# Layers' instruction lists reordered, rotary table made per unit, two entry norms placed behind their items

## The chip, the cores and the metric

One Trainium2 chip, all 8 cores. Each core runs the same program on its own sequence of 512 rows. The metric is the device time in microseconds of the slowest core. Engines are named as in the profile: PE (TensorE), ACT (ScalarE), DVE (VectorE), POOL (GpSimd), SP (SyncE, which issues the DMAs).

## What is computed

A sequence of 512 x 128 goes through a memory layer with a layer norm, six layers of windowed attention plus a gated feed-forward part, two linear recurrences with a gated mix, and a mixture of eight experts. The change lies in the six layers:

```python
def attn_layer(x, Wqkv, qs, ksc, Wo):
    q, k, v = heads(shift_tokens(x) @ Wqkv)         # 16 heads of 64
    q, k = l2norm(q) * qs, l2norm(k) * ksc
    q = q * cos * scale + rotate_half(q) * sin * scale
    k = k * cos / scale + rotate_half(k) * sin / scale
    return local_attention(q, k, v) @ Wo            # windows of 32, own and previous
def ffn_layer(x, g, bln, W1, b1, W2, b2):
    a, gate = split(layernorm(x) * g + bln @ W1 + b1)
    return a * gelu(gate) @ W2 + b2
for l in range(6):
    x = attn_layer(x, ...) + x
    x = ffn_layer(shift_tokens(x), ...) + x
```

(Written short here; the layer norm acts on the shifted tokens.) Behind the last layer the original x is added, a layer norm and an RMS norm follow, and the first recurrence takes its candidates `tanh(tanh(xn @ Wi))` from the result.

## The kernel before, in words

Three stages follow each other, with a barrier of all engines between them: `stage_fsmn`, `stage_layers`, `stage_recurrence`. Layers treats 24 items: item i is unit i % 4 (128 rows) of layer i // 4. An item needs the end of the item four before it, since that is the same unit one layer earlier. Every engine has its own list of steps, a loop over s; a call such as `rotate(s, 1, 1)` treats item s minus the last argument, the lag. The order of work on an engine is therefore written out by hand, and semaphores tie the engines together. Several items are in flight at once.

One item on its way: `shift_unit` (DVE) makes the shifted input in two parts; `project_qk` 0 to 3 and `project_v` 0 and 1 (PE, L564) write two PSUM banks in turn; `square` (ACT, L785), `rotate` (DVE, L1062 and L1068), `squares` and `floors` (DVE, L1093, L1100) give the rotated parts and the norms; POOL adds the halves (`add`, L951), takes roots (`root`, L943) and scales k (`norm`, L960). `turn_qk` (PE, L594) and `copy_qk` (ACT) transpose. `scores` (PE), `maximum` (DVE, L1107), `offset` (DVE, L1118), `exponentials` (ACT, L821), `invert` (DVE, L1126), `normalise` (DVE and POOL, L504), `turn_p`, `copy_p`, `values`, `copy_o` and `output` (PE, L676) are the attention. `attended` (DVE, L1139 and L1143), `mean`, `centre`, `centred_square`, `variance`, `epsilon`, `ln_root` (POOL, L970), `diagonal` (DVE, L1166), `spread` (PE, L698), `scaling` and `affine` are the layer norm; `gates`, `ups`, `gelu`, `hidden` (DVE, L1184), `ffn_output` (PE, L727) and `ended` (DVE, L1193) the feed-forward part. `output` of an item waits for `ended` of the item before it, as both use one PSUM bank. `copy_v` (DVE, L1084) moves v out of the projection's banks, which frees them for the next item. `next_weights` splits the next layer's qkv weights, six blocks per layer on ACT and DVE. `GROUPS` says in which order the transposes and the up product share two PSUM banks, with PE's lags.

The rotary table (L930) is made by POOL, one instruction of 128x1024 per layer. `Entry` holds the norms ahead of the recurrence, 13 short steps for a unit; `entering(s, lag)` places those of units 0 and 1 in Layers' lists, and units 2 and 3 are treated within the recurrence. The b3 block (L1003 to L1016) prepares a bias of the experts on POOL, behind its loop.

## Time and profile before

| what | us |
|---|---|
| median of 3 runs (lowest, highest) | 1015.71 (1015.68, 1015.85) |
| the profiled execution | 1015.84 |
| its span on the slowest core (core 2); all cores | 1013.8; 1008.3 to 1013.8 |
| PE, DVE, ACT, POOL busy over the span | 837.4, 858.1, 663.4, 441.3 |
| first Layers instruction, first Recurrence instruction | 40.6, 615.6 |

The share of busy time mixes stages with different limits, so it is read per stage. PE's granted clock was 1.00 (its upper level, 2.4 GHz) through the windows of the four items below and 0.50 (1.2 GHz) in the recurrence. Times in rows are microseconds from the span's start. In a timeline a row gives start, duration, engine, line and operands; in brackets, how long the engine had been idle and which instruction ended that.

### The profile page before, as it was taken

What the parts mean: (1) busy time and instruction counts of PE and PEld (TensorE: products, weight loads), DVE (VectorE), ACT (ScalarE), POOL (GpSimd) and SP (SyncE); (2) the same over time, 40 slices, a digit from 0 to 9 for tenths busy, and PEclk for the clock granted to TensorE, in tenths of its full rate; (3) what the DMA queues carried; (4) which work ended last, traced back from release to release, by engine and by line L of the source; (5) the groups of instructions that cost most, each with busy time, mean ns of one, the idle gap of its engine ahead of it and who ended that gap; (6) DMA issues with size and microseconds to landing.
All of it is one profiled execution on the core that took longest, in us unless ns stands there. A gap on an engine that the chain in (4) does not pass through costs nothing. (4 is left out here: it accounts for less than half of the span.)

```text
span 1013.8 us, 37535 instructions; the slowest of 8 cores (1008.3 to 1013.8 us)
## 1 busy us (share of the span) xinstructions
PE 837.4 (83%) x14665; PEld 666.3 (66%) x14714; DVE 858.1 (85%) x3410; ACT 663.4 (65%) x2474; POOL 441.3 (44%) x366
## 2 busy tenths in 40 slices
PE   7368999998999999999998855788788877787686
PEld 3246777777777777777777744666666666666553
DVE  7277999899899899889988325999999999999775
ACT  1137988998889899899988712554555555555333
POOL 0258878887788877878868202000000000000103
PEclk9679999999999999999999975555555555555589
DMA  4202022010210202112020001000000000000000
GB/s 113 74 11 79 13 65 79 13 56 13 90 56 12 80 12 63 36 61 56 12 76 21 1 1 29 5 4 5 4 4 4 5 4 4 5 4 4 2 1 10
DMA packets 16544, 30.07 MB, mean 30 GB/s; under 512 B 4056, under 2 KB 7408, under 8 KB 16368
## 3 DMA queue, kind: packets, MB, share of 16 engines
q1 hardware_dynamic: 16368, 27.68, 9.5%
q8 instruction: 116, 1.90, 0.8%
q14 instruction: 60, 0.49, 0.2%
HBM read 21.12 MB, written 0.26 MB: 21 GB/s over the span
## 5 line engine op out<-in xcount | busy, mean ns | idle before, releaser
L1783 DVE TENSOR_SCALAR sb_rec_scaled_w<-sb_keep_lru_w,sb_rec_state 128x128 f32<-128x128 f32 x1024 | 246.3, 281 | 1.6
L943 POOL TENSOR_TENSOR sb_lay_rn<-sb_lay_floor,sb_keep_power 128x8 f32<-128x8 f32 x96 | 165.9, 1728 | 76.3 <-DVE sb_lay_floor L1100 72.7
L821 ACT ACTIVATE sb_lay_prob<-ps_lay_bankS,sb_lay_nmax,sb_lay_rn 128x128 f32<-128x128 f32 x384 | 170.6, 473 | 7.7 <-DVE sb_lay_nmax L1118 7.6
L1829 DVE TENSOR_TENSOR_SCAN sb_rec_state<-sb_rec_factor,sb_rec_state 128x2 f32<-128x2 f32 x1024 | 143.6, 160 | 13.6 <-ACT sb_rec_factor L1689 5.7
L564 PE MATMUL ps_lay_bankA<-sb_keep_wqkv,sb_lay_xs 128*128 128x512 f32 x432 | 134.4, 429 | 20.1 <-DVE sb_keep_wqkv L1022 13.2
L951 POOL TENSOR_TENSOR sb_lay_rot<-sb_lay_rot,sb_lay_rotb 128x512 f32<-128x512 f32 x96 | 121.9, 1270 | 11.7 <-DVE sb_lay_rotb L1068 10.7
L1476 PE MATMUL ps_keep_a0even<-sb_rec_factor,sb_rec_scaled_w 128*32 128x1 f32 x2040 | 72.8, 202 | 29.2 <-ACT sb_rec_factor L1689 6.8
L564 PEld LDWEIGHTS ps_lay_bankA<-sb_keep_wqkv,sb_lay_xs 128*128 128x128 f32 x432 | 74.6, 195 | 33.7 <-issue 13.5
L1476 PE MATMUL ps_keep_a0odd<-sb_rec_factor,sb_rec_scaled_w 128*32 128x1 f32 x2048 | 73.0, 202 | 26.0 <-DVE sb_rec_scaled_w L1783 4.8
L1689 ACT ACTIVATE sb_rec_factor<-ps_keep_a0even 128x1 f32<-128x1 f32 x256 | 43.8, 171 | 75.7 <-PE ps_keep_a0even L1476 75.3
L1689 ACT ACTIVATE sb_rec_factor<-ps_keep_a0odd 128x1 f32<-128x1 f32 x256 | 43.8, 171 | 71.2 <-PE ps_keep_a0odd L1476 71.1
L1476 PEld LDWEIGHTS ps_keep_a0even<-sb_rec_factor,sb_rec_scaled_w 128*32 128x32 f32 x2040 | 51.9, 142 | 52.0 <-DVE sb_rec_scaled_w L1783 30.0
L821 ACT ACTIVATION_READ_ACCUMULATOR sb_lay_prob<-ps_lay_bankS,sb_lay_nmax,sb_lay_rn 128x1 f32 x384 | 84.6, 220 | 0.0
L1476 PEld LDWEIGHTS ps_keep_a0odd<-sb_rec_factor,sb_rec_scaled_w 128*32 128x32 f32 x2048 | 52.1, 141 | 48.4 <-DVE sb_rec_scaled_w L1783 33.3
L1759 POOL TENSOR_TENSOR sb_rec_base<-sb_keep_x,sb_keep_xn 128x256 f32<-128x256 f32 x2 | 1.7, 837 | 175.1 <-DVE sb_rec_state L1829 175.1
L1476 PE MATMUL ps_rec_a1odd<-sb_rec_factor,sb_rec_scaled_w 128*32 128x1 f32 x2048 | 72.3, 201 | 4.7 <-ACT sb_rec_factor L1689 4.3
L1093 DVE TENSOR_REDUCE sb_lay_ss<-sb_lay_sq 128x8 f32<-128x512 f32 x96 | 64.9, 676 | 10.5 <-ACT sb_lay_sq L785 10.5
L1476 PE MATMUL ps_rec_a1even<-sb_rec_factor,sb_rec_scaled_w 128*32 128x1 f32 x2040 | 72.2, 201 | 0.8 <-ACT sb_rec_factor L1689 0.5
L1107 DVE TENSOR_REDUCE sb_lay_smax<-ps_lay_bankS 128x8 f32<-128x1024 f32 x48 | 58.5, 1219 | 16.1 <-PE ps_lay_bankS L643 14.4
L176 POOL TENSOR_TENSOR sb_rec_in_rstd<-sb_rec_in_var,sb_keep_power 128x1 f32<-128x1 f32 x4 | 2.2, 550 | 159.9 <-DVE sb_rec_in_var L172 159.9
L785 ACT ACTIVATE sb_lay_sq<-ps_lay_bankA 128x512 f32<-128x512 f32 x96 | 59.9, 626 | 17.7 <-PE ps_lay_bankA L564 15.7
L1068 DVE TENSOR_TENSOR sb_lay_rotb<-ps_lay_bankA,sb_lay_tab 128x256 f32<-128x256 f32 x192 | 71.2, 411 | 0.0
(351 smaller groups left out, 2171.2 us busy)
## 6 DMA issues: line engine op xcount, KB each, us to landing
sb_keep_wraw<-att_wqkv SPq DMA_DIRECT2D x36, 256.0 KB, 5.9
sb_lay_vmix<-sb_lay_vtok SPq DMA_DIRECT2D x48, 128.0 KB, 2.3
sb_lay_wo<-att_wo SPq DMA_DIRECT2D x6, 512.0 KB, 4.6
sb_lay_w<-ffn_w SPq DMA_DIRECT2D x6, 384.0 KB, 4.7
sb_keep_wraw<-moe_w SPq DMA_DIRECT2D x6, 256.0 KB, 4.3
sb_lay_w<-ffn_w SPq DMA_DIRECT2D x6, 192.0 KB, 4.0
sb_lay_scale<-att_scale SPq DMA_DIRECT2D x6, 128.0 KB, 5.2
sb_keep_lru_w<-lru_w SPq DMA_DIRECT2D x1, 576.0 KB, 6.2
```

What stands on the lines that cost most here:

```text
L564: last = pe.matmul(bank[:, :], xs[a][:, i % 2, :], wqkv[c][:, j, :], start=(n == 0), stop=(n == 2))
L785: act.activation(sq[:, j % 2, :], bankA[j % 2][:, :], ACT.Square).then_inc(sq_done, 1)
L821: last = act.activation(prob[:, place, :], bankS[:, q % 2, k * P:(k + 1) * P], ACT.Exp, bias=nmax[:, place:place + 1], scale=rn[:, i % 2, ...
L943: pool.tensor_tensor(rn[:, i % 2, j, :], floor[:, i % 2, j, :], keep["power"][:, 0:1].broadcast_to([P, HB]), ALU.pow).then_inc(rn_done, 1)
L951: pool.tensor_tensor(rot[:, i % 2, j, :], rot[:, i % 2, j, :], rotb[:, j % 2, :], ALU.add).then_inc(added, 1)
L1068: last = dve.tensor_tensor(rotb[:, j % 2, :].rearrange("p (h e) -> p h e", e=DH)[:, :, a:a + H2], part[:, :, c:c + H2], sin, ALU.mult)
L1093: dve.tensor_reduce(ss[:, i % 2, j, :], sq[:, j % 2, :].rearrange("p (h e) -> p h e", e=DH), AX.X, ALU.add).then_inc(ss_done, 1)
L1107: dve.tensor_reduce(smax[:, g * 2 * HQ:(g + 1) * 2 * HQ], bankS[:, :, :].rearrange("p b (h e) -> p (b h) e", e=P), AX.X, ALU.max, negate=T ...
L1476: last = pe.matmul(out[m:m + COLS, :], weights[:, m:m + COLS], src, start=start, stop=stop, skip_group_check=True)
L1689: act.activation(factor[n][:, 1, t:t + 1], column(n, t), ACT.Sigmoid, scale=-1.0).then_inc(kept_scaled[n], 1)
L1783: dve.tensor_scalar(scaled_w[n][:, t % 2, :], w[:, W_HF[n], :], v[n][:, t:t + 1], None, ALU.mult).then_inc(kept_scaled[n], 1)
L1829: dve.tensor_tensor_scan(state[n][:, BEFORE:TO, t + 1], factor[n][:, :, t], state[n][:, V:TO + 1, t], 0.0, ALU.mult, ALU.add).then_inc(v_d ...
```

## The change

All four lists of Layers get another order and other lags (`LAST_LAG` and `GROUPS` follow). The table is made for one unit per item (`table_of(s, lag)`, 128x256), and DVE's first `rotate` of every item waits for it; before, the first of a layer did. The b3 block moves from behind POOL's loop to the start of step 8. The entry norms of units 0 and 1, which stood at lags 10 to 13, stand at lags 5 to 11: on each engine the steps of unit u come in the pass that follows item 20 + u. No computation is added or left out. Below are the new lists in full (the old ones stand in the code above); the body of `b3_parts` is that of the old block, word for word.

```diff
@@ -362,7 +362,7 @@
-    LAST_LAG = 13
+    LAST_LAG = 11
@@ -461,9 +461,9 @@
-        GROUPS = [("t", 3, 7), ("p", 2, 8), ("p", 3, 8), ("t", 0, 6),
-                  ("u", 0, 9), ("t", 1, 6), ("t", 2, 6), ("p", 0, 7),
-                  ("p", 1, 7)]
+        GROUPS = [("t", 3, 6), ("p", 2, 7), ("p", 3, 7), ("t", 0, 5),
+                  ("u", 0, 8), ("t", 1, 5), ("t", 2, 5), ("p", 0, 6),
+                  ("p", 1, 6)]
@@ -517,7 +517,7 @@
-                need(sp, tab_done, l - 1)
+                need(sp, tab_done, (l - 1) * UNITS)
@@ -728,50 +728,50 @@
             for s in steps():
+                variance(s, 8)
+                turn_qk(s, 3, 6)
+                turn_p(s, 2, 7)
+                values(s, 0, 7)
+                project_qk(s, 2, 5)
+                spread(s, 8)
+                turn_p(s, 3, 7)
+                u = entering(s, 9)
+                if u is not None:
+                    entry.pe_spread(pe, 2 * u)
+                project_qk(s, 3, 5)
+                scores(s, 1, 6)
+                turn_qk(s, 0, 5)
+                gates(s, 8)
+                ups(s, 8)
+                values(s, 1, 7)
+                turn_qk(s, 1, 5)
+                project_v(s, 0, 5)
+                ffn_output(s, 8)
+                u = entering(s, 9)
                 if u is not None:
                     entry.pe_variance(pe, 2 * u + 1)
+                project_v(s, 1, 5)
+                output(s, 7)
+                turn_qk(s, 2, 5)
+                project_qk(s, 0, 4)
+                u = entering(s, 9)
                 if u is not None:
                     entry.pe_spread(pe, 2 * u + 1)
+                project_qk(s, 1, 4)
+                mean(s, 7)
+                u = entering(s, 9)
                 if u is not None:
                     entry.pe_candidate(pe, u)
+                turn_p(s, 0, 6)
+                u = entering(s, 8)
                 if u is not None:
                     pe.wait_ge(v_out, NV * ITEMS)
                     entry.pe_deviation(pe, u)
+                scores(s, 0, 5)
+                turn_p(s, 1, 6)
+                u = entering(s, 8)
                 if u is not None:
                     entry.pe_variance(pe, 2 * u)
@@ -879,56 +879,59 @@
             for s in steps():
+                exponentials(s, 1, 6)
+                square(s, 2, 5)
+                copy_p(s, 2, 7)
+                u = entering(s, 9)
+                if u is not None:
+                    entry.act_copy(act, u)
+                copy_o(s, 0, 7)
+                affine(s, 8)
+                copy_p(s, 3, 7)
+                gelu(s, 0, 8)
+                gelu(s, 1, 8)
+                u = entering(s, 9)
+                if u is not None:
+                    entry.act_square_x(act, u)
+                copy_qk(s, 0, 5)
+                gelu(s, 2, 8)
                 u = entering(s, 10)
                 if u is not None:
                     entry.act_tanh_tanh(act, u)
+                square(s, 3, 5)
+                copy_o(s, 1, 7)
+                exponentials(s, 2, 6)
+                exponentials(s, 3, 6)
+                copy_qk(s, 1, 5)
+                copy_qk(s, 2, 5)
+                next_weights(s, (2, 3), 5)
+                u = entering(s, 9)
                 if u is not None:
                     entry.act_tanh(act, u)
+                square(s, 0, 4)
+                next_weights(s, (4, 5), 5)
+                square(s, 1, 4)
+                next_weights(s, (0, 1), 4)
+                centred_square(s, 7)
+                u = entering(s, 8)
+                if u is not None:
+                    entry.act_square(act, u)
+                copy_p(s, 0, 6)
+                copy_p(s, 1, 6)
+                copy_qk(s, 3, 5)
+                exponentials(s, 0, 5)
-            def table_of(l):
+            def table_of(s, lag):
+                i = item(s, lag)
+                if i is None:
+                    return
+                l, u = divmod(i, UNITS)
                 pool.wait_ge(scale_in, 16 * (l + 1))
-                need(pool, rot_sin, (l - 1) * UNITS * NQK)
-                pool.tensor_tensor(tab[:, l % 2, :, :, :, :].rearrange("p k a b e -> p k (a b e)"), table[:, :, :],
+                need(pool, rot_sin, (i - 2 * UNITS + 1) * NQK)
+                pool.tensor_tensor(tab[:, l % 2, u, :, :, :].rearrange("p a b e -> p (a b e)"), table[:, u, :], scale[:, l % 2, :],
+                                   ALU.mult).then_inc(tab_done, 1)
@@ -959,6 +962,24 @@
+            def b3_parts():
...
@@ -974,46 +995,29 @@
             pool.wait_ge(keep["table_in"], 16)
-            table_of(0)
             for s in steps():
+                if s == 8:
+                    b3_parts()
+                ln_root(s, 10)
                 add(s, 0, 7)
+                add(s, 1, 7)
                 root(s, 0, 7)
+                table_of(s, 6)
+                u = entering(s, 11)
                 if u is not None:
                     entry.pool_root(pool, 2 * u)
+                add(s, 2, 7)
                 root(s, 1, 7)
+                u = entering(s, 11)
                 if u is not None:
                     entry.pool_root(pool, 2 * u + 1)
+                root(s, 2, 7)
                 norm(s, 2, 7)
-                    table_of((s - 7) // UNITS + 1)
+                add(s, 3, 7)
+                root(s, 3, 7)
+                norm(s, 3, 7)
+                normalise(s, 2, 8)
+                normalise(s, 3, 8)
@@ -1050,8 +1054,8 @@
-                if u == 0 and j == 0:
-                    dve.wait_ge(tab_done, l + 1)
+                if j == 0:
+                    dve.wait_ge(tab_done, i + 1)
@@ -1206,64 +1210,64 @@
             for s in steps():
+                copy_v(s, 0, 2)
+                copy_v(s, 1, 2)
+                u = entering(s, 5)
                 if u is not None:
                     dve.wait_ge(x_ffn, ITEMS - UNITS + u + 1)
                     entry.dve_total(dve, u)
+                floors(s, 3, 2)
+                attended(s, 4)
+                u = entering(s, 6)
                 if u is not None:
                     entry.dve_normed(dve, u)
+                normalise(s, 0, 3)
+                normalise(s, 1, 3)
+                invert(s, 1, 3)
+                centre(s, 4)
+                rotate(s, 0, 1)
+                maximum(s, 0, 2)
+                epsilon(s, 4)
+                u = entering(s, 5)
                 if u is not None:
                     entry.dve_floor(dve, 2 * u)
+                offset(s, 0, 2)
+                next_weights(s, (2, 3), 2)
+                rotate(s, 1, 1)
+                diagonal(s, 4)
+                u = entering(s, 5)
+                if u is not None:
+                    entry.dve_diag(dve, 2 * u)
+                squares(s, 0, 1)
+                scaling(s, 4)
+                squares(s, 1, 1)
+                floors(s, 0, 1)
+                next_weights(s, (0, 1), 1)
+                next_weights(s, (4, 5), 2)
+                rotate(s, 2, 1)
+                u = entering(s, 5)
+                if u is not None:
+                    entry.dve_scale(dve, u)
+                floors(s, 1, 1)
+                maximum(s, 1, 2)
+                squares(s, 2, 1)
+                floors(s, 2, 1)
+                hidden(s, 0, 4)
+                hidden(s, 1, 4)
+                offset(s, 1, 2)
+                hidden(s, 2, 4)
+                rotate(s, 3, 1)
+                squares(s, 3, 1)
+                ended(s, 4)
+                u = entering(s, 5)
+                if u is not None:
+                    entry.dve_floor(dve, 2 * u + 1)
                 invert(s, 0, 2)
+                u = entering(s, 5)
+                if u is not None:
+                    entry.dve_diag(dve, 2 * u + 1)
                 if s - 0:
                     shift_unit(s, 0)
```

## Rows read from the trace of the kernel before

**Rows 1.** Stage windows: header, then the four items of one layer.

```profile
core 2: us, PE busy (x) PEld busy (x) DVE busy (x) ACT busy (x) POOL busy (x), PEclk, DMA share, GB/s
231.57:252.18 20.61, 19.01 (x188) 15.72 (x190) 18.79 (x46) 18.42 (x54) 16.52 (x13) 1.00 0.07 16
252.18:273.40 21.22, 19.94 (x224) 16.68 (x226) 18.62 (x46) 18.44 (x54) 16.50 (x13) 1.00 0.29 95
273.40:295.46 22.06, 20.08 (x223) 16.57 (x226) 20.41 (x50) 20.41 (x58) 18.23 (x14) 1.00 0.06 13
295.46:317.06 21.60, 20.55 (x228) 16.73 (x228) 20.11 (x49) 19.47 (x56) 17.67 (x14) 1.00 0.23 66
```

**Rows 2.** Waits of TensorE in the same layer: us, times, longest.

```profile
PE ps_lay_bankW L676 <- DVE sb_keep_x L1193: 2.6, 3, 0.9
PE ps_lay_bankW L698 <- DVE sb_lay_diag L1166: 1.4, 4, 0.4
PE ps_lay_bankW L727 <- DVE sb_lay_h L1184: 1.2, 2, 1.0
```

**Rows 3.** Timeline, VectorE, ends of items 0, 20 and 23.

```profile
124.48 0.34 DVE L1193 SCALAR_TENSOR_TENSOR sb_keep_x<-ps_lay_bankW,sb_lay_vec,sb_lay_xa 128x128 f32<-128x128 f32 x1
551.99 0.34 DVE L1193 SCALAR_TENSOR_TENSOR sb_keep_x<-ps_lay_bankW,sb_lay_vec,sb_lay_xa 128x128 f32<-128x128 f32 x1
597.33 0.35 DVE L1193 SCALAR_TENSOR_TENSOR sb_keep_x<-ps_lay_bankW,sb_lay_vec,sb_lay_xa 128x128 f32<-128x128 f32 x1 [0.66 <-PE ps_lay_bankW L727]
```

**Rows 4.** Groups of instructions by line, 60 to 560 us, VectorE.

```profile
L1100 DVE TENSOR_SCALAR sb_lay_floor<-sb_lay_ss 128x8 f32<-128x8 f32 x94 | 36.7, 390 | 0.8
L1118 DVE TENSOR_TENSOR sb_lay_nmax<-sb_lay_smax,sb_lay_rn 128x8 f32<-128x8 f32 x46 | 20.2, 440 | 0.0
L1166 DVE TENSOR_SCALAR sb_lay_diag<-sb_keep_ident,sb_lay_rstd 128x128 f32<-128x128 f32 x21 | 16.6, 791 | 0.0
```

**Rows 5.** Timeline, VectorE and GpSimd: short instructions held or free.

```profile
328.47 0.17 DVE L1100 TENSOR_SCALAR sb_lay_floor<-sb_lay_ss 128x8 f32<-128x8 f32 x1
332.29 1.27 POOL L951 TENSOR_TENSOR sb_lay_rot<-sb_lay_rot,sb_lay_rotb 128x512 f32<-128x512 f32 x1
332.39 1.20 DVE L1100 TENSOR_SCALAR sb_lay_floor<-sb_lay_ss 128x8 f32<-128x8 f32 x1
590.60 0.29 DVE L1166 TENSOR_SCALAR sb_lay_diag<-sb_keep_ident,sb_lay_rstd 128x128 f32<-128x128 f32 x1 [0.66 <-POOL sb_lay_rstd L970]
```

**Rows 6.** Timeline, GpSimd root beside VectorE's normalise.

```profile
319.30 2.01 POOL L943 TENSOR_TENSOR sb_lay_rn<-sb_lay_floor,sb_keep_power 128x8 f32<-128x8 f32 x1 [3.45 <-DVE sb_lay_floor L1100]
320.55 0.69 DVE L504 TENSOR_TENSOR sb_lay_prob<-sb_lay_prob,sb_lay_rsum 128x512 f32<-128x512 f32 x1
```

**Rows 7.** Timeline, TensorE and VectorE: the ring around output.

```profile
317.54 2.02 PE L676 MATMUL ps_lay_bankW<-sb_lay_oT,sb_lay_wo 128*128 128x128 f32 x16 [0.89 <-DVE sb_keep_x L1193]
323.63 1.22 DVE L1107 TENSOR_REDUCE sb_lay_smax<-ps_lay_bankS 128x8 f32<-128x1024 f32 x1
337.14 0.63 DVE L1084 COPY sb_lay_vtok<-ps_lay_bankA 128x512 f32<-128x512 f32 x1
337.70 0.34 DVE L1193 SCALAR_TENSOR_TENSOR sb_keep_x<-ps_lay_bankW,sb_lay_vec,sb_lay_xa 128x128 f32<-128x128 f32 x1
```

**Rows 8.** Timeline, end of Layers and start of Recurrence.

```profile
609.93 0.29 POOL L1003 CAST sb_keep_b3part<-sb_keep_b 128x128 bf16<-128x128 f32 x1
612.37 2.90 POOL L1016 TENSOR_TENSOR sb_keep_b3pick<-sb_keep_b3part,sb_keep_own 128x128 bf16<-128x128 bf16 x8
615.58 0.98 POOL L1750 MEMSET sb_rec_factor<- 128x512 f32 x2 [0.32 <-POOLq L369]
```

**Rows 9.** Timeline, GpSimd, between items 0 and 1; a table row.

```profile
72.01 1.27 POOL L951 TENSOR_TENSOR sb_lay_rot<-sb_lay_rot,sb_lay_rotb 128x512 f32<-128x512 f32 x1 [0.56 <-DVE sb_lay_rotb L1068]
76.20 1.65 POOL L943 TENSOR_TENSOR sb_lay_rn<-sb_lay_floor,sb_keep_power 128x8 f32<-128x8 f32 x1 [2.92 <-DVE sb_lay_floor L1100]
123.23 2.37 POOL L930 TENSOR_TENSOR sb_lay_tab<-sb_keep_table,sb_lay_scale 128x1024 f32<-128x1024 f32 x1
```

More of the change, by code:

```diff
@@ L757, in _ @@
                     entry.pe_deviation(pe, u)
-                ffn_output(s, 9)
-                u = entering(s, 12)
+                scores(s, 0, 5)
+                turn_p(s, 1, 6)
+                u = entering(s, 8)
                 if u is not None:
                     entry.pe_variance(pe, 2 * u)
-                project_v(s, 1, 6)
-                turn_qk(s, 1, 6)
-                output(s, 8)
-                turn_qk(s, 2, 6)
-                project_qk(s, 0, 5)
-                project_qk(s, 1, 5)
-                turn_p(s, 0, 7)
-                mean(s, 8)
-                scores(s, 0, 6)
-                turn_p(s, 1, 7)
-                u = entering(s, 12)
-                if u is not None:
-                    entry.pe_spread(pe, 2 * u)
         @block.scalar
@@ L976, in _ @@
             pool.wait_ge(keep["table_in"], 16)
-            table_of(0)
             for s in steps():
-                root(s, 3, 8)
-                add(s, 3, 8)
-                norm(s, 3, 8)
+                if s == 8:
+                    b3_parts()
+                ln_root(s, 10)
                 add(s, 0, 7)
-                normalise(s, 2, 9)
-                ln_root(s, 10)
-                normalise(s, 3, 9)
+                add(s, 1, 7)
                 root(s, 0, 7)
-                add(s, 1, 7)
-                u = entering(s, 13)
+                table_of(s, 6)
@@ L989, in _ @@
+                u = entering(s, 11)
                 if u is not None:
                     entry.pool_root(pool, 2 * u)
+                add(s, 2, 7)
                 root(s, 1, 7)
-                add(s, 2, 7)
-                root(s, 2, 7)
-                u = entering(s, 13)
+                u = entering(s, 11)
                 if u is not None:
                     entry.pool_root(pool, 2 * u + 1)
+                root(s, 2, 7)
                 norm(s, 2, 7)
-                if item(s, 7) is not None and (s - 7) % UNITS == UNITS - 1 and s - 7 + 1 < ITEMS:
-                    table_of((s - 7) // UNITS + 1)
@@ L1009, in _ @@
-            pool.tensor_tensor(b3part[:, 2, :], b3rest[:, :], b3part[:, 1, :], ALU.subtract).then_inc(b3_done, 1)
-            pool.wait_ge(b3_done, 5)
-            for n, i in enumerate(PARTS_ROW):
-                if n:
-                    pool.tensor_copy(b3part[i:i + 32, 0, :], b3part[i:i + 32, n, :]).then_inc(b3_done, 1)
-            pool.wait_ge(b3_done, 7)
-            for e in range(E):
-                pool.tensor_tensor(keep["b3pick"][:, e, :], b3part[:, 0, :], keep["own"][:, e:e + 1].broadcast_to([P, P]), ALU.mult).then_inc(b3_done, 1)
+                add(s, 3, 7)
@@ L1250, in _ @@
+                hidden(s, 1, 4)
[7 more added lines that the diff above has]
+                    entry.dve_floor(dve, 2 * u + 1)
                 invert(s, 0, 2)
-                copy_v(s, 0, 1)
-                ended(s, 4)
-                copy_v(s, 1, 1)
+                u = entering(s, 5)
+                if u is not None:
+                    entry.dve_diag(dve, 2 * u + 1)
@@ L1254, in _ @@
                 if s - 0:
                     shift_unit(s, 0)
-                floors(s, 3, 1)
-                normalise(s, 0, 2)
-                attended(s, 3)
-                normalise(s, 1, 2)
-                centre(s, 3)
-                u = entering(s, 10)
-                if u is not None:
-                    entry.dve_diag(dve, 2 * u)
-                rotate(s, 0, 0)
-                maximum(s, 0, 1)
-                invert(s, 1, 2)
 def stage_recurrence(nc, ins, keep):
```

113 lines of the change are left out of this document (16 added, 97 removed).

## The prediction

> **What bounds the kernel.** I read the slices and the timeline ends first: Layers runs from about 41 us to 597.68 us, then 17.9 us pass until the first instruction of Recurrence at 615.58 [rows 3, 8]. Recurrence and the experts behind it (400 us) are not touched, so everything is decided in Layers and in that gap.
>
> Inside Layers the views to read are the windows of one layer and the waits. The four items of a layer take 20.61, 21.22, 22.06 and 21.60 us, 85.49 together [rows 1]; item 20 ends 427.51 us after item 0 [rows 3], 5.00 times that, so the period is steady from item 0 to item 20. In those 85.49 us TensorE is busy 79.58, VectorE 77.93, ScalarE 76.74, GpSimd 68.92 (sums of the four lines) [rows 1]. No engine is full, and TensorE is nearest. Its waits name what holds it: 2.6 us for the end of the item before (L1193) ahead of the output product, 1.4 us for the diagonal (L1166), 1.2 us for the hidden values (L1184), 5.2 us in all [rows 2]. All three releasers are VectorE. So the present period is a ring: output product starts at 317.54, VectorE's `maximum(0)` at 323.63, then VectorE works almost without a gap to `ended` at 337.70, which releases the next output product [rows 7]; 6.1 + 14.1 us and a little latency are the 20.6 us of that item. TensorE alone would need 85.49 - 5.2 = 80.3 us per layer.
>
> VectorE's part of the ring is longer than its work. A 128x8 floor takes 0.17 us free and 1.20 us when it starts 0.10 us after a 1.27 us GpSimd add; both end at the same time (333.59 and 333.56) [rows 5]. The groups give the size: 94 floors at 390 ns for 172 free, 46 offsets at 440 ns (same width, 0.17 taken as free), 21 diagonals at 791 ns for 0.29 free [rows 4, 5], that is 20.5 + 12.4 + 10.5 = 43 us over 500 us, 1.8 us per item.
>
> **Part 1, the steady order.** The same instructions run; only their places change. In the new VectorE list the stretch from `maximum(0)` to `ended` no longer holds `invert(1)`, `invert(0)` and `copy_v(0)`: the copy's 337.14 to 337.70 is 0.56 us [rows 7], the two short ones some 0.2 us together as an estimate from the floor's size [rows 5]. If the port waits vanish too, the ring is 20.64 - 1.8 - 0.8 = 18.0 us; if all of them stay, 19.8 us. Both are below or at TensorE's own 20.1 us per item (80.3 / 4), so the ring stops deciding and TensorE's work does. TensorE's side of the ring (output, turns, two projections, mean, scores) has the same members as before.
>
> I followed the new lists by hand for the next late wait. (a) `ended` now stands behind `rotate(3)` and `squares(3)`, but TensorE has `values(1)`, `turn_qk(1)`, both `project_v` and `ffn_output` between the up product and output, so it should arrive about as the second `project_v` ends. (b) The diagonal follows `rotate(1)`; GpSimd's list goes from `ln_root` straight to `add(0)`, so I expect it still to be held by an add for about 0.5 us, as its 791 for 290 ns now [rows 4, 5], but `turn_p(2)`, `values(0)` and `project_qk(2)` stand ahead of the spread on TensorE and cover it. (c) `scores(1)` needs the exponentials of `scores(0)`; `variance` now stands ahead of `turn_qk(3)`. That second ring has nearly no slack. (d) Six weight splits per layer: four of them (lag 2) fall into one step. For (c) and (d) I leave 1.4 us per layer of waits; the ends are none and all 5.2 us [rows 2]. Taken: 5.2 - 1.4 = 3.8 us per layer, times 5.0 layers [rows 3] = 19 us, ends 0 and 26 us.
>
> **Part 2, the tail.** Now the norms of units 0 and 1 follow item 23's end one after the other, then GpSimd's b3 block (609.93 to 612.37 + 2.90 = 615.27), and the next stage starts at 615.58, 0.3 us later [rows 8]. In the new lists every step of unit 1's norm stands ahead of item 23's `ended` on VectorE, TensorE and GpSimd, and its last tanh behind item 23's gelu, beside the last product. What is left behind 597.68 is the 0.3 us: 615.58 - 597.68 - 0.3 = 17.6 us gone. What is late next is item 23 itself. The norms' work moves into the drain (551.99 to 597.33 for three items [rows 3]), where engines mostly wait; but `pe_deviation` of unit 1 waits for unit 0's tanh behind item 23's exponentials, and item 22's variance is queued behind it, and each short norm step sits in a list between steps of the items. I charge 2.5 us; ends 0 and 9 us (half of the present 17.9 us gap, one unit's norm wholly shown).
>
> **Part 3, b3 and the table.** The b3 block (5.34 us [rows 8]) now comes at step 8 of GpSimd's list, ahead of item 1's first add. There GpSimd idles 0.56 and 2.92 us now [rows 9]; root, adds and norm of item 1 stand behind it, and item 1's turn and scores wait for them. 5.34 - 3.48 = 1.9 us is the upper end, 0 the lower; I take 1.0, since only the fill's chain is hit once. The table is made per unit: the whole is 2.37 us [rows 9], a quarter at least 0.6 us by length; four make up to 0.5 us more per layer on an engine that is busy 68.92 of 85.49 us [rows 1]: nothing. Its new wait heads VectorE's `rotate(0)` with the whole list queued behind it, but the unit's table is made one item ahead. If that cover were gone it would cost up to 0.6 us per item. SP's wait for the scales only changes units of count.
>
> **Sum.** The profiled execution took 1015.84 us with a span of 1013.8; the median of the runs is 1015.71, so I subtract 0.1. 1015.7 - 19 - 17.6 + 2.5 + 1.0 = 982.6, rounded 982.5 us.
>
> **Rivals.** *A, the waits only move:* TensorE keeps its 5.2 us per layer, as waits for exponentials, hidden values or splits, and Part 1 gives 0 (to 1.5 us per layer): 1015.7 - 17.6 + 3.5 = 1001.6, down to 994. For it: the second ring has no slack; against it: TensorE's named waits are all for VectorE [rows 2], which gets shorter. *B, the entry norms show:* Part 1 as forecast, but one unit's norm lengthens the drain by the 9 us end: 989. *C, slower, GpSimd comes late:* `root(3)` now waits for `floors(3)` behind two copies of the next step, and `norm(3)`, two normalises and `ln_root` queue behind it, so the diagonal and TensorE's spread come late. It decides once the new waits exceed the present 1.3 us per item by more than (17.6 - 3.5) / 20 = 0.7 us; at 1.8 us more it gives 1015.7 - 14.1 + 20 x 1.8 = 1038. Against it: GpSimd has 16.6 us free per layer [rows 1]. *D, the port also closes under roots:* the new order puts both VectorE normalises beside GpSimd's `root(3)`. Held for up to a root's 1.65 us [rows 9] less what the ring can spare, 1 us per item as an estimate: 1015.7 - 14.1 + 20 = 1022. The rows against it: a VectorE normalise that starts at 320.55, inside a root that runs from 319.30 for 2.01 us, takes 0.69 us and so isn't held to the root's end at 321.31; the root is longer than another's 1.65 us [rows 6, 9]. The Trainium skill ("SBUF — State Buffer", Who interferes with whom) states that whoever takes the shared pair first keeps it for the whole instruction and the other fully blocks. By that rule a two-input root would block a two-input normalise and rival D would hold; the trace agrees for the add, which held a floor to its end, and not for the root. *E, nothing changes:* the gap is hidden anyway; no row speaks for it, since no engine works for Recurrence in it.
>
> **Chances.** Forecast with Part 1 between 1.5 and 5.2 us per layer (975 to 995): 0.66. A: 0.20. B: 0.08. C: 0.03. D: 0.02. E: 0.01. The range reaches from TensorE without any wait and no costs (1015.7 - 26 - 17.6 = 972) to rival A's upper value, 1001.5. A measurement of this kernel tells 0.2% (2 us) from no change: faster 0.94, same 0.01, slower 0.05.
>
> **What would show it.** Part 1: distance between ends of items 0 and 20 about 408 us, TensorE's waits per layer near 1.4 us, L1100 and L1118 near 0.17 to 0.25 us on average; wrong if waits of TensorE for exponentials or hidden values take the place. Part 2: first instruction of Recurrence 0.3 us after item 23's end, drain 45.3 + 2.5 us. Part 3: item 0 ends within 2 us of 124.5. The prediction fails most likely if the written order holds a ring that I did not see.

## The result, and the profile after

The changed kernel takes 1001.7 us (median of four executions) against 1015.8; the ratio is 0.985, 95% interval 0.984 to 0.987. The gain is 14 us where I forecast 33, and the time lies 0.2 us above the upper end of the range (972 to 1001.5), which I had taken from rival A. (One of the four took 1021.7 us with one die at a lower granted clock, the others 1000.2 to 1001.9; ratios leave out such executions, of which this study has a few more.) The profiled execution took 1001.56 us with a span of 999.8 on core 6; the cores reach from 993.3 to 999.8.

First the timeline of VectorE and GpSimd: ends of items 0, 20 and 23, and the first instruction of Recurrence.

```profile
129.49 0.35 DVE L1197 SCALAR_TENSOR_TENSOR sb_keep_x<-ps_lay_bankW,sb_lay_vec,sb_lay_xa 128x128 f32<-128x128 f32 x1
554.82 0.35 DVE L1197 SCALAR_TENSOR_TENSOR sb_keep_x<-ps_lay_bankW,sb_lay_vec,sb_lay_xa 128x128 f32<-128x128 f32 x1
600.42 0.35 DVE L1197 SCALAR_TENSOR_TENSOR sb_keep_x<-ps_lay_bankW,sb_lay_vec,sb_lay_xa 128x128 f32<-128x128 f32 x1 [1.29 <-PE ps_lay_bankW L727]
601.06 0.53 POOL L1754 MEMSET sb_rec_factor<- 128x512 f32 x1 [7.84 <-POOLq L369]
```

Against [rows 3, 8] this splits the span. Until item 0's end: 124.48 to 129.49, 5.0 us lost (0.5 of them before TensorE's first projection, which starts at 53.37 for 52.83). Items 0 to 20: 427.5 to 425.3, only 2.2 us gained. Items 20 to 23: 45.3 to 45.6, 0.3 lost. Item 23's end to Recurrence: 17.9 to 0.3, 17.6 gained. Together 14.5; the span fell by 14.0 and Recurrence with the experts took 398.7 for 398.2 us.

The windows of one layer's four items, to be set beside [rows 1]:

```profile
core 6: us, PE busy (x) PEld busy (x) DVE busy (x) ACT busy (x) POOL busy (x), PEclk, DMA share, GB/s
236.17:257.02 20.85, 19.62 (x192) 15.97 (x191) 19.20 (x46) 18.62 (x54) 17.08 (x15) 1.00 0.06 15
257.02:278.35 21.33, 20.41 (x227) 16.55 (x226) 19.07 (x47) 18.55 (x54) 16.99 (x15) 1.00 0.32 94
278.35:299.53 21.18, 20.41 (x227) 16.67 (x226) 19.57 (x48) 19.43 (x56) 16.83 (x15) 1.00 0.06 14
299.53:321.20 21.67, 20.59 (x227) 16.57 (x226) 20.64 (x50) 20.42 (x58) 17.68 (x15) 1.00 0.22 66
```

The layer takes 85.03 us for 85.49. The waits of TensorE in it, largest first (there are seven kinds, 4.0 us together; these are the first two):

```profile
PE ps_lay_bankA L564 <- DVE sb_lay_vtok L1088: 1.7, 3, 0.8
PE ps_lay_bankA L564 <- issue: 0.6, 1, 0.6
```

None of the three waits of [rows 2] is left. A new one leads: `project_qk(0)` waits for `copy_v`. The other five are short ones for the normalised probabilities (1.2 us) and for `copy_p` (0.5). The timeline at the end of an item tells why; first VectorE, then GpSimd, then TensorE:

```profile
321.20 0.35 DVE L1197 SCALAR_TENSOR_TENSOR sb_keep_x<-ps_lay_bankW,sb_lay_vec,sb_lay_xa 128x128 f32<-128x128 f32 x1
321.46 0.19 DVE L1130 RECIPROCAL sb_lay_rsum<-sb_lay_psum 128x8 f32<-128x8 f32 x1
321.58 1.88 DVE L1047 CAST sb_lay_xs<-sb_keep_x 64x128 fp32r<-64x128 f32 x2
323.50 0.61 DVE L1050 TENSOR_TENSOR sb_lay_xs<-sb_keep_x,sb_lay_xs 64x128 fp32r<-64x128 f32 x2
324.14 1.29 DVE L1088 COPY sb_lay_vtok<-ps_lay_bankA 128x512 f32<-128x512 f32 x2
...
321.11 1.04 POOL L963 TENSOR_TENSOR sb_lay_rot<-sb_lay_rot,sb_lay_rn 128x512 f32<-128x512 f32 x1
322.11 1.27 POOL L954 TENSOR_TENSOR sb_lay_rot<-sb_lay_rot,sb_lay_rotb 128x512 f32<-128x512 f32 x1
...
323.55 0.60 PE L594 MATMUL ps_keep_a0even<-sb_keep_ident,sb_lay_rot 128*128 128x128 f32 x4
324.98 0.70 PE L564 MATMUL ps_lay_bankA<-sb_keep_wqkv,sb_lay_xs 128*128 128x512 f32 x2 [0.82 <-DVE sb_lay_vtok L1088]
```

The shift's two casts are held by GpSimd's `norm(2)` and `add(3)`: they end at 323.46, the add at 323.38. (I call it a hold, or a port wait, when an instruction of VectorE lasts until a GpSimd operation beside it has ended, as the floor of [rows 5] does.) Behind them stand the subtraction and then the copies of v, and `project_qk(0)` needs both. The groups of VectorE's instructions between 60 and 560 us, to be set beside [rows 4], show where the port waits are:

```profile
L1047 DVE CAST sb_lay_xs<-sb_keep_x 64x128 fp32r<-64x128 f32 x46 | 35.7, 775 | 0.7
L1104 DVE TENSOR_SCALAR sb_lay_floor<-sb_lay_ss 128x8 f32<-128x8 f32 x96 | 25.2, 263 | 1.5
L1170 DVE TENSOR_SCALAR sb_lay_diag<-sb_keep_ident,sb_lay_rstd 128x128 f32<-128x128 f32 x21 | 11.5, 548 | 0.0
L1122 DVE TENSOR_TENSOR sb_lay_nmax<-sb_lay_smax,sb_lay_rn 128x8 f32<-128x8 f32 x46 | 7.7, 167 | 0.1
```

The cast had this row before:

```profile
L1043 DVE CAST sb_lay_xs<-sb_keep_x 64x128 fp32r<-64x128 f32 x46 | 10.6, 231 | 0.7
```

With the free durations of the forecast, floors lose 96 x 0.09 = 9 us (20.5 before), offsets nothing (12.4), diagonals 21 x 0.26 = 5.4 (10.5), and the casts 35.7 - 10.6 = 25 us more than before. So 39 us of hold are there again where 43 were; they stand in front of another reader.

### The profile page after: what moved, and what is told of

Read it like the earlier page. It is cut to its first block and busy times, and to the rows that moved or that the text cites. A ratio compares the mean times of both kernels' runs of the same rounds, so it can differ in the third digit from the quotient of the medians.

```text
span 999.8 us, 37615 instructions; the slowest of 8 cores (993.3 to 999.8 us)
## 1 busy us (share of the span) xinstructions
PE 843.4 (84%) x14714; PEld 666.1 (67%) x14714; DVE 861.7 (86%) x3410; ACT 665.5 (67%) x2474; POOL 439.6 (44%) x384
## 5 line engine op out<-in xcount | busy, mean ns | idle before, releaser
L946 POOL TENSOR_TENSOR sb_lay_rn<-sb_lay_floor,sb_keep_power 128x8 f32<-128x8 f32 x96 | 161.2, 1688 | 69.4 <-DVE sb_lay_floor L1104 69.2
L564 PEld LDWEIGHTS ps_lay_bankA<-sb_keep_wqkv,sb_lay_xs 128*128 128x128 f32 x432 | 74.5, 195 | 54.8 <-issue 20.5
L1693 ACT ACTIVATE sb_rec_factor<-ps_keep_a0even 128x1 f32<-128x1 f32 x256 | 43.8, 171 | 75.2 <-PE ps_keep_a0even L1480 74.8
L821 ACT ACTIVATION_READ_ACCUMULATOR sb_lay_prob<-ps_lay_bankS,sb_lay_nmax,sb_lay_rn 128x1 f32 x384 | 81.7, 213 | 0.0
L1066 DVE TENSOR_TENSOR sb_lay_rot<-ps_lay_bankA,sb_lay_tab 128x512 f32<-128x512 f32 x96 | 65.8, 685 | 13.4 <-ACT sb_lay_sq L785 12.5
L1480 PE MATMUL ps_rec_a1odd<-sb_rec_factor,sb_rec_scaled_w 128*32 128x1 f32 x2048 | 72.4, 201 | 4.7 <-ACT sb_rec_factor L1693 4.3
L1111 DVE TENSOR_REDUCE sb_lay_smax<-ps_lay_bankS 128x8 f32<-128x1024 f32 x48 | 58.6, 1220 | 20.5 <-PE ps_lay_bankS L643 17.7
L1480 PE MATMUL ps_rec_a1even<-sb_rec_factor,sb_rec_scaled_w 128*32 128x1 f32 x2040 | 72.3, 201 | 0.8 <-ACT sb_rec_factor L1693 0.5
```

Source lines behind the costliest of these rows:

```text
L564: last = pe.matmul(bank[:, :], xs[a][:, i % 2, :], wqkv[c][:, j, :], start=(n == 0), stop=(n == 2))
L821: last = act.activation(prob[:, place, :], bankS[:, q % 2, k * P:(k + 1) * P], ACT.Exp, bias=nmax[:, place:place + 1], scale=rn[:, i % 2, ...
L946: pool.tensor_tensor(rn[:, i % 2, j, :], floor[:, i % 2, j, :], keep["power"][:, 0:1].broadcast_to([P, HB]), ALU.pow).then_inc(rn_done, 1)
L1066: dve.tensor_tensor(rot[:, i % 2, j, :].rearrange("p (h e) -> p h e", e=DH), part, cos, ALU.mult).then_inc(rot_cos, 1)
L1111: dve.tensor_reduce(smax[:, g * 2 * HQ:(g + 1) * 2 * HQ], bankS[:, :, :].rearrange("p b (h e) -> p (b h) e", e=P), AX.X, ALU.max, negate=T ...
L1480: last = pe.matmul(out[m:m + COLS, :], weights[:, m:m + COLS], src, start=start, stop=stop, skip_group_check=True)
```

## The experiments

**Theory T1:** the casts held by GpSimd, with `copy_v` behind them, lie on the way from an item's end to `project_qk(0)` and set the period. **T2:** TensorE's order sets it, and a wait that is removed comes back at the next step. For the fill, **F1:** the b3 block costs it; **F2:** the new order does.

### e3: copy_v ahead of the shift

```diff
-                copy_v(s, 0, 2)          # head of VectorE's list
-                copy_v(s, 1, 2)
...
                 invert(s, 0, 2)
+                copy_v(s, 0, 1)
+                copy_v(s, 1, 1)
...
                     shift_unit(s, 0)
```

> The changed kernel with the two copies of v (copy_v) moved on VectorE from behind the shift to between invert(0) and the shift, as the kernel before had them. What is asked: whether it is copy_v standing behind the held casts, or the held casts alone, that project_qk(0) waits for. Theory T1: project_qk(0) needs both; copy_v then ends near 1.3 us after ended, the casts are held until GpSimd's add(3) ends (2.2 us after ended) and the subtraction ends 2.8 us after it, where now copy_v(0) ends 3.6 us after it: a gain of 0.3 to 0.8 us an item, 6 to 16 us in all, so 986 to 996 us. Rival T2 (TensorE's order sets the period): 1000 us or more. If the order of these two alone was the fault, the period falls to 81 and the time to 983.

Measured: 980.1 us, ratio 0.964 (0.963 to 0.966), 20.22 us an item instead of 21.27. VectorE, GpSimd and TensorE at the same place:

```profile
311.17 0.35 DVE L1197 SCALAR_TENSOR_TENSOR sb_keep_x<-ps_lay_bankW,sb_lay_vec,sb_lay_xa 128x128 f32<-128x128 f32 x1
311.44 0.19 DVE L1130 RECIPROCAL sb_lay_rsum<-sb_lay_psum 128x8 f32<-128x8 f32 x1
311.55 1.24 DVE L1088 COPY sb_lay_vtok<-ps_lay_bankA 128x512 f32<-128x512 f32 x2
312.70 0.70 DVE L1047 CAST sb_lay_xs<-sb_keep_x 64x128 fp32r<-64x128 f32 x2
313.44 0.61 DVE L1050 TENSOR_TENSOR sb_lay_xs<-sb_keep_x,sb_lay_xs 64x128 fp32r<-64x128 f32 x2
...
310.80 1.04 POOL L963 TENSOR_TENSOR sb_lay_rot<-sb_lay_rot,sb_lay_rn 128x512 f32<-128x512 f32 x1
311.80 1.27 POOL L954 TENSOR_TENSOR sb_lay_rot<-sb_lay_rot,sb_lay_rotb 128x512 f32<-128x512 f32 x1
...
313.53 0.60 PE L594 MATMUL ps_keep_a0even<-sb_keep_ident,sb_lay_rot 128*128 128x128 f32 x4
314.10 1.65 PE L564 MATMUL ps_lay_bankA<-sb_keep_wqkv,sb_lay_xs 128*128 128x512 f32 x6
```

The copies read PSUM and take their free 1.24 us while `norm(2)` and `add(3)` run; the casts come when the add is nearly done. `project_qk(0)` starts 2.93 us after `ended` instead of 3.78 and no longer waits. Of TensorE's waits in the layer 0.7 us remain. The gain is beyond the 6 to 16 us that I gave T1: this item takes 19.54 us for 20.84, 0.85 us less up to `project_qk(0)` and 0.45 less behind it. In that second part TensorE's waits for VectorE's normalised probabilities (1.0 us a layer) are gone too.

### e5: most of the holding work left out, the order kept

```diff
-                pool.tensor_tensor(rot[:, i % 2, j, :], rot[:, i % 2, j, :], rotb[:, j % 2, :], ALU.add).then_inc(added, 1)
+                w = 64 if j == 3 else BANK      # add(3) on 64 of 512 columns
+                pool.tensor_tensor(rot[:, i % 2, j, 0:w], rot[:, i % 2, j, 0:w], rotb[:, j % 2, 0:w], ALU.add).then_inc(added, 1)
...
+                h = 1 if j == 2 else HB         # norm(2) on one head of 8
```

> The changed kernel with most of norm(2) and add(3) left out on GpSimd: both work on the first 64 of their 512 columns, so the keys of those heads are wrong, and nothing else differs. Theory T1 (the hold of VectorE by these two, then copy_v, in front of project_qk(0)): cast and subtraction fall from 2.53 us to about 1.1, the ring to 19.8 us an item, and TensorE's own work decides as it does with copy_v ahead of the shift, 20.2 us an item: time about 980 us (977 to 984). If instead it was the order of copy_v and shift alone that cost, whatever GpSimd does: the period stays above 21 and the time above 996.

Measured (without 448 of the 512 columns of these two operations, so with wrong results): 974.3 us, below my 977 to 984; ratio 0.959 (0.958 to 0.960); casts 0.47 us a pair, 20.17 us an item. So it isn't the order of copy and shift by itself: with the hold gone the changed kernel's order is as good as e3's. The 6 us beyond e3 are the fill's (below) and 1 us of the steady stretch. GpSimd is also busy for some 1.7 us less per item here, which alone could have helped; but e3 reaches the same period with GpSimd's list untouched, and in the changed kernel's layer TensorE waits only 0.2 us for GpSimd.

### e4 and e10: a longer hold

```diff
                 norm(s, 2, 7)
+                spare(s, 7)              # one more 128x512 multiplication
                 add(s, 3, 7)
```

> The changed kernel with one more GpSimd multiplication of 128x512 floats (into a buffer that nobody reads, 1.04 us as norm(2) takes) between norm(2) and add(3) in each step: the hold on VectorE's casts becomes longer by that, while GpSimd's busy time goes from 69 to 73 of 85 us a layer. Theory T1: the casts last 2.6 to 2.9 us, the period grows by 0.8 to 1.05 us an item, 17 to 22 us in all, so 1019 to 1024 us. Rival T2: the casts are longer as well, but the wait has slack, and the time stays below 1005.

Measured for e4: 1018.2 us, ratio 1.0035 (1.000 to 1.007), 22.00 us an item, 0.73 more than the changed kernel. VectorE:

```profile
329.42 1.65 DVE L1056 CAST sb_lay_xs<-sb_keep_x 64x128 fp32r<-64x128 f32 x2
331.11 1.58 DVE L1059 TENSOR_TENSOR sb_lay_xs<-sb_keep_x,sb_lay_xs 64x128 fp32r<-64x128 f32 x2
```

The casts are no longer than before, which I had wrong; the subtraction is now held too. Both together last 329.42 to 332.69, 3.27 us, against 321.58 to 324.11, 2.53 us, in the changed kernel: 0.74 us more hold, 0.73 us more per item. The longer hold is paid in full.

> The kernel with copy_v ahead of the shift (980.1 us, 20.22 us an item) with the same additional multiplication of 1.04 us between norm(2) and add(3) on GpSimd that made the changed kernel 0.75 us an item slower. What is asked: how much slack the repaired order has. In its trace the subtraction ends in the same moment as turn_qk(2), which stands ahead of project_qk(0) on TensorE, so there is next to none: cast and subtraction end 0.7 to 1.0 us later, and the period grows by that, to 20.9 to 21.2 us an item, 994 to 1000 us. If the copies still cover it (the step's slack is a microsecond or more): 980 to 983 us.

Measured for e10 (e3 with the same multiplication): 998.0 us, ratio 0.981 (0.976 to 0.985), 21.01 us an item, 0.79 more than e3. TensorE's largest wait in a layer:

```profile
PE ps_lay_bankA L566 <- DVE sb_lay_xs L1059: 3.3, 4, 1.0
```

So e3 has next to no slack at this place: the way through VectorE and TensorE's own work meet at about 20.2 us.

### e2: GpSimd's root first

```diff
+                root(s, 3, 7)            # GpSimd, ahead of norm(2), add(3)
                 norm(s, 2, 7)
                 add(s, 3, 7)
-                root(s, 3, 7)
...
                 ended(s, 4)
+                floors(s, 3, 1)          # VectorE; was floors(s, 3, 2)
```

> The changed kernel with root(3) placed ahead of norm(2) and add(3) on GpSimd, and the floor that root(3) needs placed right behind the step ended on VectorE. What is asked: what holds the period of a layer at 85.0 us. Theory T1: the shift's two casts (0.46 us when free) take 1.60 to 1.88 us beside GpSimd's norm(2) and add(3), and copy_v and project_qk(0) stand behind them, so this wait of 1.3 us lies in the ring of every item; TensorE can use 0.8 us of it (its wait for copy_v), VectorE perhaps all. The casts should show 0.46 to 0.6, the period 80.5 to 82 us, and the time 983 us (978 to 987). Rival T2: TensorE's order and its own work set the period and the wait turns up at the next step: casts short as well, but a period above 84.5 and a time of 999 or more.

Measured: 1019.2 us, ratio 1.003 (1.002 to 1.004), 21.94 us an item. The casts are free, and yet it is slower than the changed kernel by 17.5 us. VectorE, then GpSimd:

```profile
328.47 0.42 DVE L1047 CAST sb_lay_xs<-sb_keep_x 64x128 fp32r<-64x128 f32 x2
...
331.21 2.41 DVE L1147 COPY sb_lay_xs<-sb_lay_xa 64x128 f32<-64x128 f32 x2
...
330.12 1.04 POOL L963 TENSOR_TENSOR sb_lay_rot<-sb_lay_rot,sb_lay_rn 128x512 f32<-128x512 f32 x1
331.12 1.28 POOL L954 TENSOR_TENSOR sb_lay_rot<-sb_lay_rot,sb_lay_rotb 128x512 f32<-128x512 f32 x1
332.48 1.04 POOL L963 TENSOR_TENSOR sb_lay_rot<-sb_lay_rot,sb_lay_rn 128x512 f32<-128x512 f32 x1
```

The hold went 2.7 us further down the list, to the two copies of `attended` (0.47 us free, 2.41 here), and the late `norm(2)` now holds `turn_qk(2)`:

```profile
PE ps_lay_bankW L684 <- DVE sb_lay_xs L1147: 1.6, 4, 0.4
PE ps_keep_a0even L594 <- POOL sb_lay_rot L963: 1.4, 2, 0.7
PE ps_keep_a0odd L594 <- POOL sb_lay_rot L963: 1.4, 2, 0.7
```

This is T2's picture and it is against my forecast for T1: freeing the named instruction is not enough, the hold must fall on instructions that don't take the port.

### e8: the table a layer at a time

```diff
+                if u:
+                    return               # table_of: once a layer, 128x1024
```

> The changed kernel with the rotary table made a layer at a time again (one operation of 2.37 us at each layer's first item instead of four of 0.73 us), at the same place of GpSimd's list: Part 3's table edit undone alone. If the edit is worth nothing in the steady stretch, as 1.64 us once a layer on GpSimd does not reach the wait that decides, the time stays within 2 us of 1001.7. If the long operation pushes norm(2) and add(3) of the first item later against the shift (they end then 1.6 us later, the hold is longer by up to that), each layer's first step becomes 0.7 to 1.6 us longer, 4 to 8 us in all: 1005 to 1010.

Measured: 1005.4 us, ratio 0.988 (0.983 to 0.993), 3.7 us more than the changed kernel. Its items 1 to 4 take 21.89, 20.61, 21.13 and 22.37 us, 86.00 a layer for 85.03; from item 0 to item 20 it loses 3.2 us. So the table edit isn't free of effect, as I had it. The place is not the one that I expected: the first item of a layer is 0.2 us longer, the fourth 1.2 us, with its casts held for less time than in the changed kernel. GpSimd and VectorE within that fourth item:

```profile
209.45 2.35 POOL L935 TENSOR_TENSOR sb_lay_tab<-sb_keep_table,sb_lay_scale 128x1024 f32<-128x1024 f32 x1
209.76 2.06 DVE L1106 TENSOR_SCALAR sb_lay_floor<-sb_lay_ss 128x8 f32<-128x8 f32 x1
```

The whole table holds a floor to its own end (211.80 and 211.82), 2.06 us for 0.16 to 0.17 free. In the changed kernel the quarter of 0.73 us holds the same floor for 0.44 us. It is the same hold again, at a third place.

### e1, e7, e11: the b3 block

```diff
-                if s == 8:
+                if s == 31:
                     b3_parts()
```

> The changed kernel with the block that splits b3 moved on GpSimd's list from the step of item 1's first add to step 31, in the drain. What is asked: where the 5 us of the fill went (item 0 ended at 129.49 us after the change, 124.48 before). Theory F1, the block itself: it stands 5.3 us long in front of item 1's first add (77.45 us instead of 72.01), so without it item 0 ends near 124.5 and the time falls by about 5, to 996.7 us. Rival F2, the new order of the lists: already the second step of the fill takes 21.2 us where the old order took 18.0 us with little work on any engine, so item 0 still ends at 128 to 129 and the time stays within 1.5 us of 1001.7. In both the drain must hide the block: Recurrence starts 0.3 us after the last item as it does now.

Measured for e1: ratio 0.995 (0.991 to 0.999); the four lowest runs are 1006.0 to 1007.4 us, so it is slower than the changed kernel by some 5 us. The fill didn't shrink: from TensorE's first projection to item 0's end 75.4 to 76.3 us on the eight cores, and 72.7 to 76.2 in the changed kernel. The block lies in GpSimd's slack there, and F1 falls. In the drain it is not hidden: items 20 to 23 take 48.9 to 50.9 us on the eight cores instead of 44.6 to 45.6, in the mean 5.0 us more, nearly the block's whole 5.3.

> The kernel before, with nothing changed but the block that splits b3, taken from behind GpSimd's loop into step 8, ahead of the same items' work as in the changed kernel: one part of the change alone. Theory F2 (the block costs nothing in the fill, as its removal gave nothing back): item 0 ends where it did, the 5.65 us between the block's start and Recurrence's first instruction go, and the time is 1010.2 us (1009.5 to 1011). Theory F1 (it costs its own length in the fill): 1015 to 1016.

Measured for e7 (the kernel before, block ahead of step 8): 1016.8 us, ratio 1.002 (0.999 to 1.005). Against my words the block stood there ahead of item 0's own root and norm; the fill went from 71.1 to 72.3 us up to 75.0 to 76.3. The tail (item 23's end to Recurrence) went only from 17.9 to 15.7 us (599.73 + 0.35 to 615.80), since in the kernel before the last norm's tanh ran beside the block until 613.0, and only the block's last 2.2 us stood alone.

> The kernel before with the b3 block in step 8 behind root(3), add(3) and norm(3) of item 0, as the changed kernel has it, and not ahead of them as the last trial had (there item 0's end came 4 us later and the tail 2 us sooner, and nothing was gained). If the 4 us were the block standing ahead of item 0's own root and norm, the fill is now 71.7 to 73 us from the first projection to item 0's end, the tail stays 16.1 us, and the time is 1013 to 1014.5. If the block costs its length wherever it stands in the fill of the old order: 1016 to 1018.

Measured for e11: five cores have 72.4 to 73.0 us of fill, a cost of 0.8 us (the other three, with a mean clock of 0.775 to 0.792 for 0.796 to 0.802, have 74.5 to 75.5), and 15.5 to 15.8 us of tail. The lowest runs are 1014.5 and 1014.6 us, where I had forecast 1013 to 1014.5; the ratio is 1.001 (0.999 to 1.003), so a gain of 1 to 2 us isn't settled by the times. By the rows the block alone takes 2.2 us off the old order's tail and costs its fill 0.8.

### e6: the entry norms two steps later

```diff
-    LAST_LAG = 11
+    LAST_LAG = 13
-                u = entering(s, 9)       # and 2 more for every other lag
+                u = entering(s, 11)
```

> The changed kernel with every operation of the entry norms two steps later, and two steps more in the loops: Part 2 of the change undone. If the norms standing right behind their items gave the 17.6 us of the tail less the 5.7 us of the b3 block, the steady stretch stays as it is (85.0 us a layer), Recurrence starts about 12 us after the last item instead of 0.3, and the time is 1001.7 + 12 less the 0.3 that the norms cost in the drain, about 1013 (1010 to 1015). If the norms cost much more within the drain than was seen, the drain gets shorter than 45.6 us by that.

Measured: ratio 0.998 (0.997 to 0.999), 1014.9 us. The steady stretch is unchanged (21.26 us an item). The last `ended` and GpSimd's two roots of unit 1, then Recurrence:

```profile
601.44 0.35 DVE L1197 SCALAR_TENSOR_TENSOR sb_keep_x<-ps_lay_bankW,sb_lay_vec,sb_lay_xa 128x128 f32<-128x128 f32 x1 [0.58 <-PE ps_lay_bankW L727]
...
607.03 0.54 POOL L176 TENSOR_TENSOR sb_lay_in_rstd<-sb_lay_in_var,sb_keep_power 128x1 f32<-128x1 f32 x1 [4.55 <-DVE sb_lay_in_var L172]
610.33 0.54 POOL L176 TENSOR_TENSOR sb_lay_in_rstd<-sb_lay_in_var,sb_keep_power 128x1 f32<-128x1 f32 x1 [2.76 <-DVE sb_lay_in_var L172]
614.21 0.99 POOL L1754 MEMSET sb_rec_factor<- 128x512 f32 x2 [3.33 <-POOLq L369]
```

The gap is 614.21 - 601.79 = 12.4 us. Most of the tail's gain comes from where the norms stand. That the 12 us of my expectation were met is partly luck: it took 5.7 us off for the b3 block, and e7 and e11 give the block 2.2. Without the block the old order's tail is 15.5 to 15.7 us, this one's 12.4; the 3.2 us between them belong to the order of the lists in a way that no run separates.

### e9, e12: TensorE kept busy in the fill

```diff
+            def warm(s, last=6):
+                if 5 <= s <= last:
+                    for k in range(8):   # 3 in e12
+                        pe.matmul(psLN, keep["ones"][:, :], keep["ones"][:, :], start=True, stop=True)
```

Both stand on e3, at three places where TensorE waits. The reason is in these windows. They show the third step of the fill, from one shift to the next, on the changed kernel's core 6, on its core 0, and in the kernel before:

```profile
86.72:107.93 21.21, 17.78 (x187) 12.98 (x186) 16.34 (x36) 14.20 (x46) 16.66 (x13) 0.92 0.31 94
```
```profile
85.17:103.85 18.68, 15.96 (x187) 11.94 (x186) 15.48 (x36) 14.46 (x47) 17.46 (x14) 1.00 0.42 107
```
```profile
85.59:103.55 17.96, 16.28 (x190) 12.52 (x192) 14.77 (x36) 14.43 (x48) 15.94 (x12) 1.00 0.35 112
```

> The kernel with copy_v ahead of the shift (980.1 us), and with 8 matmuls of 128x128 that nobody reads at three places of TensorE's steps 5 and 6 and one of step 7, where it waits in the fill. What is asked: the fill from TensorE's first projection to item 0's end takes 74.5 to 75.5 us there and 72.8 to 76.2 after the change, on cores whose granted clock falls to the lower level (0.54 to 0.66 between 90 and 95 us), and 71.7 before, where it stays at the higher from 85 us on; the two cores of the changed kernel that keep it take 72.8. Theory: about 2 us of the fill's loss is this clock. Then all cores take 72.5 to 73.5 and the time is 978 us. If the clock is only a companion, or the extra matmuls stand in the way: 980 or more.

Measured for e9: 979.0 us (977.9 to 981.0), fill 74.8 to 76.6 us. The clock of the step is 0.94 to 1.00, but TensorE is busy for 21 to 22.5 us of it: what the clock gave, the extra matmuls took.

> The kernel with copy_v ahead of the shift and the idle matmuls of the fill again, 3 at each place and not 8: with 8 the granted clock of the third step was at 0.95 to 1.00 (0.84 to 0.92 without them), but TensorE was busy for 21 to 22.5 us of that step (18.1 to 19.7 without them) and the fill no shorter. If the clock costs the fill 1.5 to 2.5 us, as the cores of the changed kernel show against each other (18.7 us for the third step at 1.00, 20.1 to 21.5 at 0.92 to 0.84), three matmuls keep some of it and fit in the waits: fill 73 to 74 us instead of 75, time 978 to 979. If it stays at 75 or the clock is not kept, nothing is gained: 980.

Measured for e12: 978.3 us, ratio 0.963 (0.961 to 0.965), fill 73.9 to 74.3 us on all cores instead of 74.5 to 75.5. On the four cores that have the clock at 1.00 the step still takes 20.1 to 21.0 us, with the extra matmuls in it. Keeping the clock gave back 1 us of e3's fill. How the 3 us that the new order costs in the fill (71.7 to 74.7, mean of the cores) divide isn't settled: the changed kernel's cores 0 and 2, which stay at 1.00 in this step, have fills of 72.8 and 72.7 us, the other six 74.6 to 76.2. The work that e5 leaves out has a part in it: in e5 the fill is 69.6 to 70.4 us, and the step takes 18.0 to 18.2 us at 1.00 on all cores. e12 is the fastest full version, 37.6 us below the kernel before and 23 below the changed one.

## Why the prediction was wrong

**The reading of the present kernel** held as far as it went: the waits of [rows 2] are gone, and VectorE was what TensorE waited for.

**Part 1 failed**, 19 us forecast and 2.2 measured, at the step "if all of them stay, 19.8 us. Both are below or at TensorE's own 20.1 us per item (80.3 / 4), so the ring stops deciding and TensorE's work does". I followed the ring only from `maximum(0)` to `ended` and the output product, and took `copy_v` as gone because it had left that stretch. It had moved behind the shift. In the new order no wait of the output product for `ended` stands in TensorE's list between 60 and 560 us; the ring closes at `project_qk(0)`, which needs the shift and the copy: 3.78 us from `ended` to its start (321.20 to 324.98), then 17.06 us to the next `ended` at 342.04. And my end "if all port waits stay" left them where they were. They moved into the new piece, 1.47 us of the 2.53 for casts and subtraction (0.46 + 0.60 free). Without the hold `project_qk(0)` starts 2.71 us after `ended` (e5), and before the change it was 2.70. TensorE's own work was right: 20.2 us an item in e3 and e5 for 20.1 forecast. With the copies ahead of the shift the time is 980.1, near the forecast of 982.5, but that closeness is partly luck: in e3's profiled execution the steady stretch gains 23.1 us for the 19 forecast and the drain costs nothing for 2.5, while the fill costs 4.2 for 1.0 and the part behind Layers 1.2 for nothing.

**The points followed:** (a) holds, `ended` at 321.20 comes as the second `project_v` runs. (b) holds: the diagonal is still held, by 0.26 us on average (0.5 forecast), and no wait for it is left. (c) and (d) didn't occur: no wait for exponentials or splits stands in TensorE's list of the layer. What I feared was not what came.

**Part 2** was right in its size, 17.6 us, with the drain costing 0.3 for the 2.5 us charged. How it divides I had wrong: I read norms and b3 block as one after the other, but the block's first 3.1 us (609.93 to 613.04) ran beside the last norm's end. Of the 17.9 us the block alone was worth 2.2 to 2.4 (e7, e11), and in the new order the places of the norms are worth 12.1 (e6, 12.4 less 0.3); some 3 us between the two are the new lists' as a whole.

**Part 3:** the block cost nothing in the fill (1.0 charged; without it, in e1, the fill is no shorter). "item 0 ends within 2 us of 124.5" failed all the same: the end came 5.0 us late on the profiled core, and the fill is 3.0 us longer in the mean of the cores. The sum had no term for what the order of the lists does to the fill. "The table is made per unit: nothing" was wrong in the favourable direction. The sum asked only whether GpSimd has time for it, and not whom GpSimd holds meanwhile: with the whole table a floor of VectorE is held for 2.06 us a layer (e8), and the steady stretch is 3.2 us longer.

**The rivals.** A gave the time, 1001.6, and its mechanism in general, a wait in place of the one removed; its list of candidates (exponentials, hidden values, splits) didn't hold the one that came. That its sum is met to 0.1 us is luck: it had 3.5 us for fill and drain together and nothing for Part 1, measured were 5.3 and a gain of 2.2. B, C and E didn't occur. D is refuted in the changed kernel too, where the root isn't longer either:

```profile
325.70 1.64 POOL L946 TENSOR_TENSOR sb_lay_rn<-sb_lay_floor,sb_keep_power 128x8 f32<-128x8 f32 x1 [2.32 <-DVE sb_lay_floor L1104]
325.85 0.47 DVE L1147 COPY sb_lay_xs<-sb_lay_xa 64x128 f32<-64x128 f32 x2
326.36 0.69 DVE L504 TENSOR_TENSOR sb_lay_prob<-sb_lay_prob,sb_lay_rsum 128x512 f32<-128x512 f32 x1
```

The root runs until 327.34; the copies and the normalise inside it take their free 0.47 and 0.69 us, so the rule that the prediction cites for this rival doesn't hold for the root here either. The sum in the end (fill 5.0, drain 0.3, and 0.5 behind Layers): 1015.7 - 2.2 + 5.0 + 0.3 - 17.6 + 0.5 = 1001.7.

## What to carry to other kernels

When an instruction leaves the stretch that you have timed, follow it to its new place and ask who waits for it there; a ring is closed only when every engine's first late step is found, not when the old one is. A wait for a shared port is not removed by moving it: what counts is which instruction it falls on, so put one that doesn't take the port (here a copy out of PSUM) into the time in which the other engine holds it. And an edit judged free on a lightly used engine may be worth a microsecond a layer if that engine's operation holds another engine while it runs (here the table).
